# Loading a pair's raw scan matrices on another condition, and moving a wait to the copy into the scan matrices

## The diff under test

The step `mats` of pairs 2 to 7 moves from slot b-3 to slot b-11 of the order. Its DMA no longer waits for the last scan step of head 2i-3, but for `w` of that head and for the last `pe` of pair i-2. ScalarE waits for that last scan step ahead of the copy behind `pm` 1. For pairs 0 and 1 `mats` stands at slot -22. The list is otherwise in the same order.

```diff
@@ ssm_order: b = 12 * (2 * i - 3)
-        put(max(b - 3, -22), 0.0, "mats", i)
+        put(b - 11 if i > 1 else -22, 0.0, "mats", i)
@@ gpsimd, step "mats"
                 if i >= 2:
-                    e.wait_ge(s["p_sc"], o_sc[(2 * i - 3, 8)] + 1)
+                    e.wait_ge(s["p_w"], 2 * i - 2)
+                    e.wait_ge(s["p_pp"], o_pp[("pe", i - 2, 1)] + 1)
                 if i >= 3:
                     e.wait_ge(s["p_y"], 4 * (2 * i - 5) + 4)
@@ scalar, steps "pm"
                 if st[0] == "pm":
                     l = st[2]
+                    if l == 1 and i >= 2:
+                        e.wait_ge(s["p_sc"], o_sc[(2 * i - 3, 8)] + 1)
                     e.activation(xpair(i, l), ps[:, 0:256 if l == 9 else 512], AF.Copy
                                  ).then_inc(s["a_pp"], 1)
```

## The computation

```python
def step(h, ut):                     # A, Bm, Cm, Dm: one 128x128 matrix for each head
    h = einsum('hij,hbj->hbi', A, h) + einsum('hij,hbj->hbi', Bm, ut)
    y = einsum('hij,hbj->hbi', Cm, h) + einsum('hij,hbj->hbi', Dm, ut)
    return (h, y)
...
h = (layernorm(x) @ in_w + in_b).reshape(B_, T_, 16, 128)
y = ssm_heads(h, A, Bm, Cm, Dm)      # lax.scan over the 2048 tokens
x = x + y @ out_w + out_b
m = layernorm(x);  x + gelu(m @ w1 + b1) @ w2 + b2
...
for e in range(8):
    out = out + combine[:, e, None] * (xn @ Wa[e] @ Wb[e])
```

## The kernel as it stood

| | |
|---|---|
| median of 3 runs | 2695.44 us |
| profiled execution, its own time | 2697.44 us |
| its span (core 2, the slowest) | 2695.9 us |
| spans of the 8 cores | 2681.0 to 2695.9 us |
| TensorE matmuls busy | 2606.9 us, 97% |
| VectorE, ScalarE, GpSimd busy | 697.7, 378.6, 149.3 us |
| granted TensorE clock, core 2 | 0.996 |
| TensorE busy from 291 to 530 us (SSM stage) | 203.07 of 239.00 us, granted clock 0.96 |

### Its profile

The page is one execution under the profiler, slowest core; times in us unless marked ns, Lnnn a source line. Parts: engine busy times, 40 slices in busy tenths (PEclk is TensorE's granted clock), DMA queues, the critical chain, the costliest instruction groups (busy, mean ns, idle before and its releaser), DMA issues.

```text
span 2695.9 us, 31459 instructions; the slowest of 8 cores (2681.0 to 2695.9 us)
## 1 busy us (share of the span) xinstructions
PE 2606.9 (97%) x13047; PEld 1220.7 (45%) x13304; DVE 697.7 (26%) x727; ACT 378.6 (14%) x399; POOL 149.3 (6%) x280
## 2 busy tenths in 40 slices
PE   5999888899999999999999999999999999999999
PEld 3544444444444444444444444444444444444454
DVE  6410243335557302201300310320230130031023
ACT  5511332311123210010011001001001001100100
POOL 0000000000000000000000000000000000000000
PEclk9999999999999999999999999999999999999999
DMA  9330133342212332124123213213212321321499
GB/s 228 103 60 10 42 54 55 65 104 40 39 28 38 46 55 40 18 38 59 28 32 55 40 23 51 41 20 53 46 20 39 55 32 24 59 40 20 63 235 296
DMA packets 64122, 161.07 MB, mean 60 GB/s; under 512 B 10089, under 2 KB 20329, under 8 KB 61426
## 3 DMA queue, kind: packets, MB, share of 16 engines
q0 software_dynamic: 41504, 95.47, 23.9%
q1 hardware_dynamic: 22482, 63.57, 8.1%
HBM read 233.46 MB, written 21.01 MB: 94 GB/s over the span
## 4 chain that ended last, share of the span: by engine, by line
PE 93%; DMA 3%; issue 2%; DVE 1%; ACT 1%; SPq 0%; POOL 0%; DVEq 0%; ACTq 0%; another core or an unknown queue 0%; POOLq 0%
PE pt_a L894 16%; PE pt_b L894 16%; PE pt_a L912 14%; PE pt_b L912 14%; PE pt_a L674 7%; PE pt_a L831 4%; PE pt_b L831 4%; PE pt_b L815 3%; PE pt_a L854 2%; PE pt_a L941 2%; PE pt_b L854 2%; PE pt_b L941 2%; DMA pool<-mats_p 1%; PE pt_a L788 1%; DMA pool<-x 1%
## 5 line engine op out<-in xcount | busy, mean ns | idle before, releaser
L894 PE MATMUL pt_b<-bufB,pool 128*128 128x512 bf16 x2004 | 444.9, 379 | 2.3
L894 PE MATMUL pt_a<-bufB,pool 128*128 128x512 bf16 x2008 | 444.7, 379 | 2.1
L912 PE MATMUL pt_a<-pool 128*128 128x512 bf16 x1758 | 393.8, 379 | 1.8
L912 PE MATMUL pt_b<-pool 128*128 128x512 bf16 x1756 | 393.7, 379 | 1.9
L1155 DVE TENSOR_TENSOR bufA<-pt_a,bufA 128x2048 bf16<-128x2048 f32 x48 | 110.0, 2292 | 884.9 <-PE pt_a L912 884.9
L894 PEld LDWEIGHTS pt_a<-bufB,pool 128*128 128x128 bf16 x2048 | 200.7, 98 | 241.3
L894 PEld LDWEIGHTS pt_b<-bufB,pool 128*128 128x128 bf16 x2048 | 200.1, 98 | 241.9
L912 PEld LDWEIGHTS pt_b<-pool 128*128 128x128 bf16 x1792 | 175.5, 98 | 211.3
L912 PEld LDWEIGHTS pt_a<-pool 128*128 128x128 bf16 x1792 | 175.2, 98 | 211.6
L674 PE MATMUL pt_a<-bufA,pool 128*128 128x512 bf16 x996 | 225.5, 384 | 5.4 <-DVE pool L1044 3.2
L1265 ACT ACTIVATE pool<-pt_a,b_c 128x2048 bf16<-128x2048 f32 x32 | 62.9, 1967 | 1140.9 <-PE pt_a L894 1140.9
(11 more groups left out here) (178 smaller groups left out, 1573.0 us busy)
## 6 DMA issues: line engine op xcount, KB each, us to landing
pool<-w_p POOLq DMA_DIRECT2D x64, 512.0 KB, 5.8
pool<-w_p POOLq DMA_DIRECT2D x112, 256.0 KB, 4.1
pool<-x SPq DMA_DIRECT2D x16, 1024.0 KB, 9.3
bufB<-x SPq DMA_DIRECT2D x32, 512.0 KB, 19.2
out<-bufB SPq DMA_DIRECT2D x32, 512.0 KB, 17.2
pool<-in_w_p POOLq DMA_DIRECT2D x16, 512.0 KB, 7.7
pool<-out_w_p POOLq DMA_DIRECT2D x16, 512.0 KB, 6.0
pool<-wa_p POOLq DMA_DIRECT2D x16, 256.0 KB, 6.1
```

The source lines that it names most:

```text
L894: i = e.matmul(pt[mh % 2][:, g * SEG:(g + 1) * SEG], w1sl(mh)[:, k * 128:(k + 1) * 128], B(k, g * SEG, (g + 1) * SEG), start=(k == 0), sto ...
L912: i = e.matmul(pt[m % 2][:, g * SEG:(g + 1) * SEG], w2ring(n)[:, k * 128:(k + 1) * 128], pool2[:, k * D + g * SEG:k * D + (g + 1) * SEG], ...
```

## Forecast, written ahead of the run

TensorE was taken to bound the kernel. Core 3, ending last after the change, gains 12.4 us of stops plus about 6 us of clock, 18.4 us: 2695.4 - 18.4 = 2677.0 us, with a range of 2671 to 2686 us.

## Measured

Change in run time: -0.51%.

The changed kernel takes 2682.03 us (median of 5 runs, 2679.91 to 2682.94), against 2695.44 us before: 13.4 us less, ratio 0.9949 with a 95% interval of 0.9934 to 0.9964, that is 9.7 to 17.8 us. Its profiled execution took 2679.91 us, the fastest of the five.

The account below looks back on a forecast made before the run.

Parts of the forecast that it names:

- All six stops vanish: TensorE's DMA stops at the first preparation step of six pairs: longest wait 4.4 us, so all should vanish.
- The load goes out 13.7 us earlier, ten slots of 1.37 us: Raw-matrix load tied to w, 10 slots ahead of the last scan step; 24 slots in 32.92 us give 1.37 us each.
- No work is added, and the expert-weight loads keep their own conditions: Whole kernel: the change adds no work, and the wa loads keep their own conditions; no size given.
- The new wait on ScalarE is free: ScalarE, ahead of the second copy: the wait asks for a scan step 7 slots earlier, long done, and costs nothing.
- The stops cost twice: TensorE after DMA stops: it runs partly at the lower clock, losing 6.1 us together besides core 2's 15.8 us of stops.
- About 6 us of clock on core 3: Core 3, after its shorter stops: about 6 us of low-clock loss, added to 12.4 us of stops for 18.4 us.
- its three windows: Core 2, after stops: granted clock 0.57 over 4 us, 0.59 over 4 us, 0.54 over 6 us, losing 6.1 us together.
- 2695.4 - 18.4 = 2677.0 us: Whole kernel: time before minus core 3's gain, as core 3 then ends last and TensorE's saving is kept.
- the clock term: Core 3, behind its stops: about 6 us of the predicted 18.4 us gain, from no longer running at the lower clock.
- The way to the other side, more low clock without pauses: TensorE meets short scan-addition waits, drops clock more often: gain lost, some 5 us more, 2700 us; slower given 0.02 chance.

## Review

### Why the prediction was right, and where its sizes were off

The main cause of the measured outcome: the load of a pair's raw matrices now goes out as soon as the matrices that it overwrites have been read, 16.7 us ahead of TensorE's first use where it had been 4.6 us (mean of six loads and 8 cores). Before, a load took 6.4 us to land on the mean, so TensorE stopped at all six; now the shortest lead is 16.4 us and the longest landing 8.7 us, and the stops are gone. They had been 11.7 us on the mean core, and with them went 4.9 us of clock loss (time multiplied by the share of the clock not granted). The scan stage, from the first to the last preparation matmul, fell from 232.3 to 218.2 us, and everything behind it takes as long as before (2166.1 us on core 3 in both kernels).

- *All six stops vanish.* Right. TensorE's wait for these DMAs was 9.4 to 15.8 us on the cores before, and none is recorded on any core after. With the new conditions alone the kernel took 2683.7 us; with the new place in the list alone it took 2694.5 us, the time of before. With the load released two slots of the order earlier than before, a lead of 7.7 us, it took 2683.7 us: a much smaller change of the wait would have taken most of it.
- *The load goes out 13.7 us earlier, ten slots of 1.37 us.* Right in kind, a little large: the lead grew by 12.1 us on the mean. The 1.37 us came from 32.92 us between two loads, which held TensorE's stop and a low spell; in the changed kernel successive loads are 29.2 us apart on the mean, 1.22 us a slot. With the longest landing at 8.7 us it made no difference.
- *No work is added, and the expert-weight loads keep their own conditions.* Right, but it left out what the place in the list gives. With the new conditions in the old place the load of pair 3 queued behind two expert-weight loads on GpSimd and a stop of up to 3.0 us stayed; the new place is worth 2.1 us of the stage.
- *The new wait on ScalarE is free.* The traces agree: in the changed kernel ScalarE's copies behind the preparation matmuls wait on core 3 for these matmuls (L703, L705) and for no scan matmul, and TensorE's waits for those copies are 0.6 us in sum on core 3, 0.7 us before. It was not taken away by itself in a run.
- *The stops cost twice.* Right in kind. With needless matmuls put into the stops of the kernel before, no low-clock spell was left, and 11.7 us of stops gave way to 9.7 us of filling and 1.0 us of stops, 1.0 us less; the stage was 3.3 us shorter, so 2.3 us came back with the clock. With the same matmuls in the changed kernel, the stages of the two filled kernels differ by 1.1 us and their stops by 1.0 us: without the low clock a stop costs about its length. With the load released two slots later than before, the stage grew by 13.1 us and the stops by 9.2 us.
- *About 6 us of clock on core 3.* This is the term that was mis-sized. It was carried over from core 2, and lost clock was taken as lost time one for one. Core 3 had 5.1 us of clock loss behind the stage's start, and its stage gave back 15.5 us, 12.4 us of stops and 3.1 us beyond them. Over the 48 stages of six kernels (8 cores each) a fit puts a microsecond of clock loss at 0.69 us; the kernels with the needless matmuls put it at about half a microsecond (2.3 us for 4.9 us). On core 2 the sum was short as well: its three windows held 6.1 us of 8.5 us of clock loss in the stage. A part of the reason is that a spell can begin while TensorE still stands, where the low clock costs nothing: of the 4.9 us on the mean core before, 4.3 us lay in the 6 us behind the end of a stop. The rest of the reason is open.
- *2695.4 - 18.4 = 2677.0 us.* The measured 2682.0 us lies in the range, 5 us above the point. Of these 18.4 us core 3 showed 17.7 us from one profiled execution to the other (2695.9 to 2678.2 us). That this comes so near is luck: 2.2 us of it came ahead of the stage, where the change does nothing (it began at 295.7 us and then at 293.5 us), and made up for most of the clock term that was too large. The mean core gained 14.5 us of span. The weak step is the use of the slowest core of one execution: core 3 was slowest as much because it began the stage last of all (295.7 us against 292.5 us on the mean) as by its stops (12.4 against 11.7 us), core 2 because its stops were the longest (15.8 us), and that execution (2697.44 us) was itself 2.0 us above the median from which the gain was then subtracted. After the change the stages are alike, 217.7 to 218.6 us, and the slowest core is one that began the stage late.
- *The way to the other side, more low clock without pauses,* did not come: from 311 us on the granted clock is 1.00.

The Trainium skill, "TensorE: Matmul & The Clock Gate", section "What's actually happening", states that a gate passes half or all of the clock's pulses to the array by how busy it has lately been, 1.2 GHz when cold and 2.4 GHz when busy. The trace agrees: windows behind long stops are granted 0.54 to 0.59, and with the stops filled no such window is left. The Trainium skill, "DMA: Bandwidth & Descriptors", section "Rules for kernel authors", advises to issue a DMA early and to wait for it late; the trace agrees: with 12.1 us more between the issue of a load and its first use, the kernel is 13.4 us faster.

### What to carry to other kernels

A load that waits for "the last user of the place" should wait for the last user of the bytes that it overwrites; later writers of the other bytes in that place can carry the remaining wait, where it is free. Where loads are issued one after the other from one list, as on GpSimd here, a load's place there has to move with its condition: the conditions alone gave 11.9 of 14.1 us here, the place alone nothing that the time could show. The test to make beforehand is lead against landing, load by load and core by core: 7.7 us of lead still left a stop wherever a load took longer to land. To size such a change, take the mean over the cores of the stop in the trace, add half to two thirds of the clock lost behind the stops, and do not take the gain of the slowest core of a single execution.

### What the runs showed of the hardware

The clock behind a stop is all or nothing, and how often it falls goes with the length of the stop. Over the five kernels with unfilled stops, 163 stops were counted, each with the clock loss in the 6 us behind it: that loss was either 0 or at least 1.3 us, and the second is called a spell here. None of the 53 stops under 1.5 us was followed by a spell, 6 of the 18 from 1.5 to 2 us, 35 of the 46 from 2 to 3 us, and 43 of the 46 over 3 us. In these 6 us a spell has 1.3 to 1.7 us of clock loss in most cases, 2.3 to 3.0 us in some. With 8 matmuls put ahead of the wait, none of the stops that stayed (0.2 to 2.13 us) had one.

A transfer took longer when it was issued right behind others. With the new conditions in the old place, the loads of pairs 2 and 3 went out 1.1 us behind two expert-weight loads, and landed 9.0 and 9.6 us after their issue (mean of 8 cores); the other four took 4.8 to 5.3 us. The longest was that of pair 3 on core 6, 11.0 us. In the changed kernel, with no such load right ahead of them, the median of the six was 4.8 us and the longest 8.7 us.
